# A routed feed-forward in split one-pass products over all tiles, and a norm and router staged over all tiles

## The diff under test

In the second layer's feed-forward the loop over groups is unrolled into one over the 16 tiles, so that the next tile's vectors are started ahead across the groups too, and the output product of a tile is issued one tile later. The fp32 products are replaced by three products of operands split in two float32r parts (high by high, high by low, low by high). ScalarE makes the high parts and VectorE the low ones: of the weights once, of the normed inputs once per group and of the transposed spread once per tile. The order of A and B is changed to rank before block, which makes the sum over blocks run over neighbouring elements. In the last layer the statistics of all groups come first, then the norms of all groups, which are written straight to where they are kept; TensorE turns a group ahead of scoring the one before, all logits go to one bank, and one copy takes them out. The rows are stored group by group. The transposes and logits there stay in fp32.

```diff
+    last_group = GROUPS - 1
+    wah, wal = (k.sb(f"wa_{n}", [P, KC, NA * RK], F32R) for n in ("high", "low"))
+    wbh, wbl = (k.sb(f"wb_{n}", [P, AC, D], F32R) for n in ("high", "low"))
+    wwh, wwl = (k.sb(f"ww_{n}", [P, KC, D], F32R) for n in ("high", "low"))
+    biash, biasl = (k.sb(f"bias_{n}", [1, D], F32R) for n in ("high", "low"))
+    ones = k.sb("ones", [1, P], F32R)
+    xh = k.sb("xh", [P, 2, KC, T], F32R)
+    xl = k.sb("xl", [P, 2, KC, T], F32R)
+    vec = k.sb("vec", [P, 2, RK, NA])
...
+            def copy_high(n):
+                act.wait_ge(*sT_psum(0, n + 1))
+                if n >= 2:
+                    act.wait_ge(*out_psum(0, n - 1))
+                for j in range(2):
+                    act.activation(sTh[:, n % 2, j * AC // 2:(j + 1) * AC // 2, :],
+                                   TP[j][:, :].rearrange("p (c l) -> p c l", l=P), ACT.Copy).then_inc(high_ready.sem, 1)
+
+            act.wait_ge(*own)
+            act.activation(wah[:, :, :], wa, ACT.Copy).then_inc(high_set.sem, 1)
+            act.activation(ones[:, :], k.c["ones"][0:1, :], ACT.Copy)
+            act.activation(biash[:, :], bias[0:1], ACT.Copy)
+            act.activation(wwh[:, :, :], ww, ACT.Copy).then_inc(high_set.sem, 1)
...
+            for n in range(BATCH):
+                g, t = n // TG + 1, n % TG
+                if n + 1 < BATCH:
+                    take(n + 1)
+                if t == 2 and g <= last_group:
+                    of_group(g)
+                    norm.scalar(act, g)
+                copy_high(n)
...
+            def combine(n):
+                chain(dve.tensor_tensor(picked[:, :, :], vec[:, n % 2], route[:, :, :].broadcast_to([P, RK, NA]),
+                                        ALU.mult))
+                chain(dve.tensor_reduce(v[:, :, 0], picked[:, :, :], AX.X, ALU.add))
+                if n >= 2:
+                    dve.wait_ge(*sT_psum(0, n - 1))
+                dve.tensor_tensor(spread[:, n % 2], route[:, :, :].broadcast_to([P, RK, NA]),
+                                  v[:, :, :].broadcast_to([P, RK, NA]), ALU.mult).then_inc(spread_ready.sem, 1)
+                dve.wait_ge(*spread_ready(0, n + 1))
+
+            def take_low(n):
+                if n >= 2:
+                    dve.wait_ge(*out_psum(0, n - 1))
+                for j in range(2):
+                    dve.wait_ge(*high_ready(0, 2 * n + j + 1))
+                    at = slice(j * AC // 2, (j + 1) * AC // 2)
+                    dve.tensor_tensor(sTl[:, n % 2, at, :], TP[j][:, :].rearrange("p (c l) -> p c l", l=P),
+                                      sTh[:, n % 2, at, :].bitcast(F32), ALU.subtract).then_inc(low_ready.sem, 1)
...
+            norm.vector(dve, 0)
+            dve.wait_ge(*high_set(0, 1))
+            dve.tensor_tensor(wal[:, :, :], wa, wah[:, :, :].bitcast(F32), ALU.subtract).then_inc(low_set.sem, 1)
+            of_group(0)
+            norm.split(dve, 0)
+            dve.wait_ge(*high_set(0, 2))
+            dve.tensor_tensor(biasl[:, :], bias[0:1], biash[:, :].bitcast(F32), ALU.subtract)
+            dve.tensor_tensor(wwl[:, :, :], ww, wwh[:, :, :].bitcast(F32), ALU.subtract).then_inc(low_set.sem, 1)
             dve.wait_ge(*set_up(0, 1))
-            chain = Chain(dve, steps)
...
+            for n in range(BATCH):
+                g, t = n // TG + 1, n % TG
+                choose(n)
+                if n >= 1:
+                    take_low(n - 1)
+                combine(n)
+                if n == 0:
+                    dve.wait_ge(*high_set(0, 3))
+                    dve.tensor_tensor(wbl[:, :, :], wb, wbh[:, :, :].bitcast(F32), ALU.subtract).then_inc(low_set.sem, 1)
+                if n >= 2:
+                    add(n - 2)
+                if g <= last_group:
+                    if t == 0:
...
+            def vectors(n):
+                g, t = n // TG, n % TG
+                if n == 0:
+                    pe.wait_ge(*low_set(0, 1))
+                if t == 0:
+                    pe.wait_ge(*norm.rest_ready(g, 2))
+                if n >= 1:
+                    pe.wait_ge(*vec_ready(0, n))
+                for j in range(2):
+                    for c in range(KC):
+                        last = three(pe, VP[j][:, :], (xh, xl), (wah, wal), (slice(None), g % 2, c, slice(t * P, (t + 1) * P)),
+                                     (slice(None), c, slice(j * 512, (j + 1) * 512)), c == 0, c == KC - 1)
+                last.then_inc(vec_psum.sem, 1)
+
+            def turn(n):
+                pe.wait_ge(*spread_ready(0, n + 1))
+                if n >= 1:
+                    pe.wait_ge(*low_ready(0, 2 * n))
+                flat = spread[:, n % 2].rearrange("p r a -> p (r a)")
+                for c in range(AC):
+                    last = pe.transpose(TP[c // 4][:, c % 4 * P:(c % 4 + 1) * P], flat[:, c * P:(c + 1) * P], k.c["ident"])
+                last.then_inc(sT_psum.sem, 1)
+
+            def project_out(n):
+                g, t = n // TG, n % TG
+                if n == 0:
+                    pe.wait_ge(*low_set(0, 3))
+                if n >= 2:
+                    pe.wait_ge(*x_added(0, n - 1))
+                out = O[n % 2][:, 0:D]
+                for part in (biash, biasl):
+                    pe.matmul(out, ones[:, :], part[:, :], start=part is biash, stop=False)
+                for c in range(KC):
+                    three(pe, out, (xh, xl), (wwh, wwl), (slice(None), g % 2, c, slice(t * P, (t + 1) * P)),
+                          (slice(None), c, slice(None)), False, False)
+                pe.wait_ge(*low_ready(0, 2 * n + 2))
+                for c in range(AC):
+                    last = three(pe, out, (sTh, sTl), (wbh, wbl), (slice(None), n % 2, c, slice(None)),
+                                 (slice(None), c, slice(None)), False, c == AC - 1)
+                last.then_inc(out_psum.sem, 1)
+
             norm.tensor(pe, 0)
-            with pe.Fori(0, GROUPS) as i:
-                pe.wait_ge(*norm.step_open(i, 1))
-                pe.wait_ge(*norm.xnT_ready(i, 2))
...
-                    pe.matmul(out, k.c["ones"][0:1, :], bias, start=True, stop=False)
-                    for c in range(KC):
-                        pe.matmul(out, k.xnT[:, c, t * P:(t + 1) * P], ww[:, c, :], start=False, stop=False)
-                    pe.wait_ge(*sT_ready(i, t + 1))
-                    for c in range(AC):
-                        last = pe.matmul(out, sT[:, c, :], wb[:, c, :], start=False, stop=c == AC - 1)
...
+            for n in range(BATCH):
+                g, t = n // TG + 1, n % TG
+                if n + 1 < BATCH:
+                    vectors(n + 1)
+                if n >= 1:
+                    project_out(n - 1)
+                turn(n)
+                if t == 1 and g <= last_group:
+                    norm.tensor(pe, g)
+            project_out(BATCH - 1)
 
...
-                sp.wait_ge(*kept(0, GROUPS))
-                sp.dma_start(rows[0:ROWS, :].rearrange("(b p) d -> p b d", p=P), xn_all[:, :, :]).then_inc(rows_stored.sem, 16)
-                sp.wait_ge(*rows_stored(0, 64))
+                for g in range(GROUPS):
+                    at = of_group(g)
+                    sp.wait_ge(*xn_ready(0, 2 * g + 2))
+                    sp.dma_start(rows[g * T:(g + 1) * T, :].rearrange("(b p) d -> p b d", p=P),
+                                 xn_all[:, at, :]).then_inc(rows_stored.sem, 16)
...
                 pe.wait_ge(*gate_loaded(0, 16))
-                with pe.Fori(0, GROUPS) as i:
-                    norm.tensor(pe, i)
-                    pe.wait_ge(*norm.xnT_ready(i, 2))
-                    for t in range(TG):
-                        last = project_rows(pe, k, k.psum[2][:, t * EXPERTS:(t + 1) * EXPERTS], gate, 0, EXPERTS, t)
...
-                with dve.Fori(0, GROUPS) as i:
-                    norm.vector(dve, i)
-                    dve.wait_ge(*logits_psum(i, 1))
-                    for t in range(TG):
-                        last = dve.tensor_copy(logit[:, i * TG + t, 0:EXPERTS],
-                                               k.psum[2][:, t * EXPERTS:(t + 1) * EXPERTS])
-                    last.then_inc(logits_ready.sem, 1)
-                    dve.wait_ge(*logits_ready(i, 1))
-                    dve.wait_ge(*kept(i, 1))
+                for g in range(GROUPS):
+                    for b in range(g * TG, (g + 1) * TG):
+                        last = dve.bn_stats(bn[:, b, :], k.x[:, b, :])
+                    last.then_inc(stats_ready.sem, 1)
+                for g in range(GROUPS):
+                    dve.wait_ge(*stats_ready(0, g + 1))
+                    if g == GROUPS - 1:
+                        dve.memset(k.spare[:, :], 0.0)
+                    for b in range(g * TG, (g + 1) * TG):
+                        last = dve.bn_aggr(mv[:, b, :], bn[:, b, :])
+                    last.then_inc(var_ready.sem, 1)
+                for g in range(GROUPS):
+                    dve.wait_ge(*rstd_ready(0, g + 1))
```

(209 more changed lines are left out.)

11 lines of the change are left out of this document (9 added, 2 removed).

## What the kernel has to compute

```python
def _layernorm(x, axis=-1, eps=1e-05):
    m = jnp.mean(x, axis=axis, keepdims=True)
    v = jnp.var(x, axis=axis, keepdims=True)
    return (x - m) / jnp.sqrt(v + eps)
...
    def _L1_ffn_ref(x, A, B, W, bias):
        TOPK = 4
        vecs = jnp.einsum('arh,bsh->bsar', A, x)
        arrows = jnp.linalg.norm(vecs, axis=-1)
        _, idx = jax.lax.top_k(arrows, TOPK)
        routes = jax.nn.one_hot(idx, arrows.shape[-1], dtype=x.dtype).sum(-2) / TOPK
        v = jnp.einsum('bsa,bsar->bsr', routes, vecs)
        delta = jnp.einsum('bsa,ajr,bsr->bsj', routes, B, v)
        base = jnp.einsum('bsh,jh->bsj', x, W) + bias
        return base + delta
...
    def _L3_ffn_ref(hidden_states, gate_w, w1, w2, w3):
        x = hidden_states.reshape(-1, H)
        router_logits = x @ gate_w.T
        probs = jax.nn.softmax(router_logits.astype(jnp.float32), axis=-1)
        top_w, top_i = jax.lax.top_k(probs, TOP_K)
...
    x = x + _L1_ffn_ref(_layernorm(x, axis=-1), L1_ffn_A, L1_ffn_B, L1_ffn_W, L1_ffn_bias)
...
    x = x + _L3_ffn_ref(_layernorm(x, axis=-1), L3_ffn_gate_w, L3_ffn_w1, L3_ffn_w2, L3_ffn_w3)
```

## Baseline

| what | us |
|---|---|
| median of three runs | 2583.82 |
| the three runs | 2600.79, 2583.82, 2582.02 |
| the profiled execution's own time | 2592.56 |
| its span in the profile | 2590.7 |
| second layer's feed-forward (first norm to the next phase's first norm) | 819.38 to 1031.88 |
| last layer's norms and logits (first norm to the first choice) | 2110.82 to 2155.21 |

### One profiled run, no edit

The page is one execution under the profiler, slowest core; times in us unless marked ns, Lnnn a source line. Parts: engine busy times, 40 slices in busy tenths (PEclk is TensorE's granted clock), DMA queues, the critical chain, the costliest instruction groups (busy, mean ns, idle before and its releaser), DMA issues. The chain is left out here.

```text
span 2590.7 us, 46556 instructions
## 1 busy us (share of the span) xinstructions
PE 2188.7 (84%) x18630; PEld 1599.8 (62%) x18633; DVE 1555.2 (60%) x2954; ACT 1225.6 (47%) x2456; POOL 251.8 (10%) x237
## 2 busy tenths in 40 slices
PE   7879979899797888899879999759799664999996
PEld 5644448566554555455547666538566444999996
DVE  3434376565365565677747666686657335666663
ACT  3237614445364222555536455735478211666663
POOL 0010000000210000000000000000100001344442
PEclk9969989799899999899989999969799655999998
DMA  2010010000100000100000010000000113566663
GB/s 91 28 66 9 2 62 9 25 1 1 53 18 31 0 0 13 51 1 1 1 21 9 8 57 0 33 0 1 1 2 2 49 53 128 184 208 207 209 204 96
DMA packets 62541, 125.43 MB, mean 48 GB/s; under 512 B 15960, under 2 KB 45273, under 8 KB 62201
## 3 DMA queue, kind: packets, MB, share of 16 engines
q1 hardware_dynamic: 53530, 110.83, 12.7%
q0 software_dynamic: 8832, 12.06, 2.3%
HBM read 109.18 MB, written 15.80 MB: 48 GB/s over the span
## 5 line engine op out<-in xcount | busy, mean ns | idle before, releaser
L248 PE MATMUL ps<-all_xnT,all_w 128*128 128x512 f32 (+2 forms) x496 | 259.0, 661 | 12.7 <-DVEq L1823 6.9
L256 PE MATMUL ps<-ffn_xh,ffn_wh 128*128 128x256 f32 x644 | 184.8, 287 | 1.5 <-DVE ffn_xl L3932 1.5
L256 PE MATMUL ps<-ffn_xh,ffn_wl 128*128 128x256 f32 x644 | 183.0, 284 | 0.0
L256 PE MATMUL ps<-ffn_xl,ffn_wh 128*128 128x256 f32 x644 | 183.0, 284 | 0.0
L210 POOL TENSOR_TENSOR all_rstd<-all_mv,all_cst 128x4 f32<-128x4 f32 x51 | 10.4, 204 | 1681.6 <-DVE all_mv L193 1626.7
L248 PEld LDWEIGHTS ps<-all_xnT,all_w 128*128 128x128 f32 (+2 forms) x496 | 94.5, 205 | 123.2 <-issue 108.8
L3927 DVE TENSOR_TENSOR ffn_wl<-ffn_fresh,ffn_wh 128x1792 fp32r<-128x1792 f32 x69 | 139.4, 2023 | 26.2 <-ACT ffn_wh L3805 26.2
L1840 DVE SCALAR_TENSOR_TENSOR attn_xc<-attn_cx,all_w,attn_xc 128x512 f32<-128x512 f32 (+1 forms) x144 | 107.4, 750 | 64.3 <-ACT attn_xc L1690 60.9
L256 PEld LDWEIGHTS ps<-ffn_xh,ffn_wh 128*128 128x128 f32 x644 | 124.3, 193 | 1.9 <-DVE ffn_xl L3932 1.9
L263 PE MATMUL ps<-all_w,all_xnT 128*128 128x256 f32 (+3 forms) x384 | 114.0, 443 | 13.4 <-ACT ffn_vec L2433 8.6
L256 PEld LDWEIGHTS ps<-ffn_xl,ffn_wh 128*128 128x128 f32 x644 | 124.2, 193 | 0.0
(11 more groups left out here) (427 smaller groups left out, 5592.9 us busy)
## 6 DMA issues: line engine op xcount, KB each, us to landing
ffn_fresh<-in_l3f_w SPq DMA_DIRECT2D x69, 896.0 KB, 4.8
all_w<-in_ctxT SPq DMA_DIRECT2D x8, 512.0 KB, 6.8
xattn_ctxT<-in_ctxT SPq DMA_DIRECT2D x8, 512.0 KB, 4.2
all_x<-in_x_rows SPq DMA_DIRECT2D x4, 512.0 KB, 7.4
all_x<-x_seq SPq DMA_DIRECT2D x4, 512.0 KB, 5.5
all_w<-in_ctx SPq DMA_DIRECT2D x4, 512.0 KB, 4.2
all_w<-in_l2x_o SPq DMA_DIRECT2D x1, 2048.0 KB, 9.4
all_w<-in_l2f_up SPq DMA_DIRECT2D x1, 2048.0 KB, 9.8
```

The lines of the kernel that those rows point to most:

```text
L248: last = pe.matmul(out, w[:, c, n0:n1], k.xnT[:, c, a:b], start=start and c == 0, stop=stop and c == KC - 1)
L256: last = pe.matmul(out, a, b, start=start and n == 0, stop=stop and n == 2)
```

## Expected

VectorE was to bound the feed-forward at 9.6 us per tile (212 to 176 us, minus 36) and TensorE at a clock of 0.50 the router's pipeline (minus 14): minus 50, so 2533 us, range 2513 to 2556.

## On the chip

Change in run time: -3.1%.

The changed kernel takes 2507.32 us (median of four runs, 2503.75 to 2514.24) against 2588.03 us for the one before in the same series: a ratio of 0.9691 with a 95% interval of 0.9662 to 0.9719, 80.7 us faster. The profiled execution took 2514.24 us, its span is 2512.5 us.

A forecast was written before the change was run, and what follows sets the result against it.

The forecast's parts named there:

- The stages that matter: Second layer's feed-forward and last layer's norm and router alone change, between barriers: minus 36 and minus 14 us.
- VectorE takes over as the limit: Feed-forward: TensorE then needs about 8 us per tile, and VectorE becomes the longer at 9 us, 9.6 with waits.
- 9.6 us per tile for VectorE: Feed-forward: 9 us of VectorE work plus short waits for ScalarE's copy; 16 tiles take 154 us, the stage 176.
- One-pass products: Feed-forward on TensorE: three split terms cost 0.36 us at 256 columns, 0.72 at 512, against fp32's 0.46 and 0.90.
- The borders: Feed-forward: group borders, where each engine waits on the next, go; no separate size given.
- The rival, TensorE granted 1.2 GHz in the feed-forward: TensorE waiting on VectorE: 16 us a tile, stage 278 us, kernel about 2636; slower by over 1% given 0.04.
- The router: Last layer: serial 11.2 us group rounds become a pipeline; logits after about 8 + 22 us instead of 44, minus 14.

## Review

### Why the forecast had the direction right and the size too small

The main cause of the measured 80.7 us is the feed-forward of the second layer, which fell from 212.6 to 156.8 us, and in it the removal of the group borders more than the one-pass products. With the borders put back and the products left split, it took 189.7 us, 32.9 more, and the whole kernel 30.8 more. With the products put back to fp32 and the borders left out, it took 168.8 us, only 12.0 more, and the whole kernel 8.9 more. The two savings are not simply added: seen from the kernel before, the loop without borders, with its new layout and its new order of issue, saves 43.8 us with fp32 products, and the split a further 12.0; the other way round, the split, the layout and the order save 22.9 and the missing borders 32.9. What the layout and the order are worth by themselves was not measured.

The forecast was 2533 us, 2513 to 2556; the measured 2507.3 lies 5.7 us below the range. Of the 30.7 us by which the saving beat the forecast 50, the feed-forward gave 19.8 and the router 5.2; the rest lies in code that did not change and in the scatter of the runs. Step by step:

- **The stages that matter: right.** The two changed stages gave 55.8 and 19.2 us, 75.0 of the 78.2 us between the two profiled spans. The other stages differ by 5.3 us less to 1.5 us more. The 5.3 are the third layer's mixer, and cannot be credited to the change: with the same code that stage took 303.8 us in the kernel before, 298.5 in the changed one, and 299.7 to 307.4 in the four variants that were run.
- **VectorE takes over as the limit: right.** With 0.69 us of work added to VectorE for every tile, the tile became 0.69 us longer; with 0.68 us added to TensorE, 0.27 us longer. VectorE sets the period and TensorE follows 0.4 us behind in the mean, so it needs about 8.1 us a tile (an estimate from these numbers); the forecast said about 8.
- **The step that failed: 9.6 us per tile for VectorE, as 9 of work and 0.6 of waits for ScalarE's copy. Measured were 8.48.** Over the 15 steps from the first to the last tile that is 16.8 us, most of the 19.8 by which the stage beat its estimate (36 us of saving forecast, 55.8 measured). The largest piece are the waits, which did not come: VectorE makes the low part of a tile's transposes only after the next tile's choice, by which time the copy was done in all but one of the 15 steps, where 0.3 us were lost. The work was rounded up as well. The forecast's terms add up to 8.8 and were called 9. Counted from start to start (the rows below this list), a tile without norms takes VectorE 7.5 us: 5.0 for the four passes of 1,024 elements (forecast 4.8), 0.9 for the choice (1.0), 1.2 for the low part of the transposes (1.4; its two instructions of 0.69 us overlap) and 0.3 for the sum (0.4). The norm of a group and its split into two parts lengthen three steps by 4.2 us in all; three groups need them, which is 0.8 per tile and not 1.2. The low part of B adds 2.2 us to the first step. In 127.5 us VectorE was busy for 122.1.
- **One-pass products: right in size.** Three of 256 columns take 0.36 us and three of 512 columns 0.69 (forecast 0.36 and 0.72). The fp32 prices of 0.46 and 0.90 beside them hold the tail of the last product; from start to start an fp32 product took 0.43 and 0.88. As the limit moves to VectorE, a part of the gain is not collected: with fp32 products and no borders TensorE sets a period of 9.25 us a tile, split products would let it go to about 8.1, and VectorE stops it at 8.48.
- **The borders: named, not sized.** The forecast spread 206 us evenly as 12.9 us a tile; its new time, built from VectorE's work alone, did not need their price. In the trace before, a step inside a group took 9.8 us in the mean and one across a border 22.0, so the three borders cost about 36 us. With split products and the borders in place a border step still took 17.9 to 18.7 us, in one of them 8.79 with VectorE waiting for the next tile's vectors. The chain of transposes, copy, products, vectors, copy, choice and spreading has little beside it there.
- **The rival, TensorE granted 1.2 GHz in the feed-forward: did not happen.** In stretches of 50 us inside the stage the granted clock rose from 0.93 to 1.00 of 2.4 GHz, since TensorE no longer stood still at borders; with the borders put back it was 0.90. The Trainium skill ("TensorE: Matmul & The Clock Gate", section "Loop structure matters more than you think") says that the loop nest decides whether the products stay at the full clock, and these traces agree.
- **The router: right, sized too small (14 us forecast, 19.2 measured), and 3.1 us of it did not come in every execution.** TensorE was assumed to stay at 1.2 GHz with 22 us of work. In the changed kernel's profile it was busy for 17.2 us at a mean clock of 0.61 of 2.4 GHz: two groups were scored in 2.27 us each, where one took 3.58 before, and the other two in 6.83 together. But in two of the four variants, whose router is the same, no group was scored in under 3.4 us, TensorE was busy for 20.3 us, and the stage took 3.1 us longer, so that it would save 16.1 and not 19.2. So the closer packing of the work alone does not raise the clock; what does was not found.

VectorE in the changed kernel, from one spreading to the next, in a step without norms:

```profile
953.94 1.22 DVE L2489 TENSOR_TENSOR ffn_spread<-ffn_route,ffn_v 128x1024 f32<-128x1024 f32 x1
955.20 0.42 DVE L2504 TENSOR_TENSOR all_x<-ps,all_x 128x256 f32<-128x256 f32 x1
955.54 1.21 DVE L2474 TENSOR_REDUCE ffn_power<-ffn_sq 128x64 f32<-128x1024 f32 x1
956.79 0.22 DVE L2476 MAX8 ffn_best<-ffn_power 128x8 f32<-128x64 f32 x1
...
957.73 1.29 DVE L2499 TENSOR_TENSOR ffn_sT_low<-ps,ffn_sT_high 128x512 fp32r<-128x512 f32 x2
958.94 1.22 DVE L2484 TENSOR_TENSOR ffn_picked<-ffn_vec,ffn_route 128x1024 f32<-128x1024 f32 x1
960.19 1.22 DVE L2486 TENSOR_REDUCE ffn_v<-ffn_picked 128x16 f32<-128x1024 f32 x1
961.44 1.23 DVE L2489 TENSOR_TENSOR ffn_spread<-ffn_route,ffn_v 128x1024 f32<-128x1024 f32 x1
```

The router's first 25 us (busy us of PE, PEld, DVE, ACT and POOL with counts; granted clock; DMA share; GB/s), in the changed kernel and then in the variant with fp32 products, which gets through 82 records of TensorE's work instead of 96:

```profile
2050.90:2075.90 25.00, 17.07 (x96) 17.10 (x96) 11.87 (x49) 4.67 (x8) 5.60 (x10) 0.61 0.54 179
...
2049.40:2074.40 25.00, 17.02 (x82) 17.05 (x82) 11.86 (x49) 4.79 (x8) 5.60 (x10) 0.54 0.54 179
```

The changed router was not undone in a run; its share is the difference of one stage between two barriers in the two traces.

### What to carry to other kernels

Ahead of replacing an operation by a cheaper one, split the mean step of a loop into its kinds: here a step of 12.26 us was 9.8 inside a group and 22.0 across its border, and unrolling the loop so that the next tile's vectors start ahead across the border gave more (33 to 44 us) than the cheaper products (12 to 23); the larger number of each pair also holds the new layout and order of issue. When a cheaper operation hands the limit to another engine, the new period is that engine's sum of starts, not of durations, and a wait belongs into it only where the order of issue leaves no work in between. Judge a part of a kernel by its own stage: unchanged stages moved by up to 9 us between these profiles.

### What was not expected of the hardware

- Stages with the same code differ between executions: in the six profiles the third layer's mixer took 298.5 to 307.4 us, the third layer's feed-forward with the fourth layer's self-attention 340.1 to 347.6, and all that stands ahead of the second layer's feed-forward 812.8 to 820.9. For the mixer the granted clock goes along at the ends of the range: its mean over the stage was 0.94 at 298.5 us and 0.91 at 307.4.
- The new layout made the sum over blocks on VectorE faster, 1,878 to 1,220 ns, and the squares on ScalarE slower, since they are now written in steps of 64 bytes: 601 ns before, 1,071 after. ScalarE has time to spare there (26 of 50 us busy), and VectorE waited for the squares only ahead of the first tile, so the slower write costs nothing in the steps of this loop. The Trainium skill ("SBUF — State Buffer", section "Door 1: The DMA port swizzle") says that SBUF has lines of 16 bytes and that each access which crosses to a new line pays a penalty; both changes agree with that. The group before and after the change:

```profile
L2432 ACT ACTIVATE ffn_sq<-ps 128x512 f32<-128x512 f32 x32 | 19.2, 601 | 96.3 <-PE ps L263 96.3
...
L2438 ACT ACTIVATE ffn_sq<-ps 128x512 f32<-128x512 f32 x32 | 34.3, 1071 | 38.6 <-PE ps L256 38.6
```
